# Four partial tables instead of sixteen for a scatter-add, and a tail by groups of node blocks

### Which function is being tuned?

```python
def _L3_gnn_ref(x, edge_index, edge_weight, W):
    n = x.shape[0]
    h = x @ W.T
    loop = jnp.arange(n, dtype=edge_index.dtype)
    dst = jnp.concatenate([edge_index[0], loop])
    src = jnp.concatenate([edge_index[1], loop])
    x_j = h[src] * edge_weight[src][:, None]
    return jax.ops.segment_sum(x_j, dst, num_segments=n)
...
x = _layernorm(x + _L3_gnn_ref(x, edge_index, node_vec, L3_gnn_W), axis=-1)
```

### Which lines change?

The scatter-adds of a chunk go to four tables in turn. Before each one GpSimd waits until the one before it to the same table has landed; every table has a semaphore of its own, and ScalarE and VectorE wait for all four. Only four tables are zeroed at the start. At the end the nodes' own rows are added to x ahead of the loads; the tables are loaded by seven groups of seven node blocks, all four for a group, each to a buffer of its own, and each group is summed, normalized and stored by itself, with the second half of a group's norm behind the first half of the next one.

```diff
-TABLES = 2 * CH
+TABLES = 4
...
-        sumsT = big[:, 0:2 * BLOCKS * D].rearrange("p (a b) -> p a b", a=2)
+        GD = GB * D
+        sumsT = [big[:, 0:BLOCKS * D], big[:, BLOCKS * D:2 * BLOCKS * D], hN[:, :], linN[:, :]]
...
-        w_tab = [sem(f"w_tab{j}") for j in range(2)]
+        w_tab = [sem(f"w_tab{t}") for t in range(TABLES)]
...
             for w in w_tab:
-                sp.wait_ge(w, 16 * CH * CHUNKS // 2)
-            for t in range(TABLES):
-                sp.wait_ge(t_use, t + 1)
-                sp.dma_start(sumsT[:, t % 2, :],
-                             sums_d[t].rearrange("(p b) d -> p (b d)", p=P)[:, 0:BLOCKS * D]
-                             ).then_inc(t_ld[t % 2], 16)
-
-            full_o = out[0:full, :].rearrange("(b p) d -> p b d", p=P)
-            sp.wait_ge(o_rdy, 1)
-            sp.dma_start(full_o, xv[:, 0:BLOCKS - 1, :]).then_inc(o_done, 16)
+                sp.wait_ge(w, 16 * CH * CHUNKS // TABLES)
+            sp.wait_ge(k_free, CHUNKS + 3)
+            for g in range(GROUPS):
+                part = slice(g * GD, (g + 1) * GD)
+                for t in range(TABLES):
+                    sp.dma_start(sumsT[t][:, part],
+                                 sums_d[t].rearrange("(p b) d -> p (b d)", p=P)[:, part]).then_inc(t_ld[g], 16)
+            for g in range(GROUPS):
+                lo, hi = g * GB, min((g + 1) * GB, BLOCKS - 1)
+                sp.wait_ge(o_rdy, g + 1)
+                sp.dma_start(out[lo * P:hi * P, :].rearrange("(b p) d -> p b d", p=P),
+                             xv[:, lo:hi, :]).then_inc(o_done, 16)
...
                     for r in range(CH):
-                        pool.indirect_dma_start(sums_d[j * CH + r],
+                        t = r % TABLES
+                        if not (first and j == 0 and r < TABLES):
+
+                            pool.wait_ge(w_tab[t], added[t].v)
+                            hold(pool)
+                        added[t].next(16)
+                        pool.indirect_dma_start(sums_d[t],
                                                 bass.IndirectOffsetOnAxis(ap=idxb[:, j, r:r + 1], axis=0),
                                                 sums_out[:, j, r * D:(r + 1) * D], None,
-                                                compute_op=ALU.add).then_inc(w_tab[j], 16)
+                                                compute_op=ALU.add).then_inc(w_tab[t], 16)
...
                     if not first:
-                        a.wait_ge(w_tab[j], z[j].next(16 * CH))
+                        done = z.next(16 * CH // TABLES)
+                        for w in w_tab:
+                            a.wait_ge(w, done)
                     A.copy(sums_out[:, j, :], acc[:, 2 + j, :]).then_inc(out_rdy, 1)
...
+            def norm_a(g):
+
+                part, b = slice(g * GD, (g + 1) * GD), slice(g * GB, (g + 1) * GB)
+                xg = xN[:, part]
+                v.wait_ge(t_ld[g], 16 * TABLES)
+                for table in sumsT:
+                    link(V.tensor_tensor(xg, xg, table[:, part], ALU.add))
+                m, var = nodev[:, 0, b], nodev[:, 1, b]
+                sq = msgF[:, (g % 2) * GD:(g % 2 + 1) * GD]
+                link(V.tensor_reduce(m, x3[:, b, :], X, ALU.add))
+                link(V.tensor_scalar(m, m, 1.0 / D, None, ALU.mult))
+                link(V.tensor_tensor(x3[:, b, :], x3[:, b, :], m.unsqueeze(2).to_broadcast([P, GB, D]), ALU.subtract))
+                link(V.tensor_tensor(sq, xg, xg, ALU.mult))
+                link(V.tensor_reduce(var, sq.rearrange("p (b d) -> p b d", d=D), X, ALU.add))
+                V.tensor_scalar(var, var, 1.0 / D, LN_EPS, ALU.mult, ALU.add).then_inc(n_exp, 1)
+
+            def norm_b(g):
+
+                b = slice(g * GB, (g + 1) * GB)
+                m, sd = nodev[:, 0, b], nodev[:, 2, b]
+                v.wait_ge(n_expd, n_ex.next())
+                link(V.reciprocal(m, sd))
+                V.tensor_tensor(x3[:, b, :], x3[:, b, :], m.unsqueeze(2).to_broadcast([P, GB, D]),
+                                ALU.mult).then_inc(o_rdy, 1)
+
+            for g in range(GROUPS):
+                norm_a(g)
+                if g:
+                    norm_b(g - 1)
+            norm_b(GROUPS - 1)
```

More of the change, by code:

```diff
@@ L284, in gnn @@
         idx_rdy = sem("idx_rdy")
-        t_ld = [sem(f"t_ld{j}") for j in range(2)]
-        t_use = sem("t_use")
+        t_ld = [sem(f"t_ld{g}") for g in range(GROUPS)]
         o_rdy = sem("o_rdy")
@@ L486, in _ @@
             for w in w_tab:
-                sp.wait_ge(w, 16 * CH * CHUNKS // 2)
-            for t in range(TABLES):
-                sp.wait_ge(t_use, t + 1)
-                sp.dma_start(sumsT[:, t % 2, :],
-                             sums_d[t].rearrange("(p b) d -> p (b d)", p=P)[:, 0:BLOCKS * D]
-                             ).then_inc(t_ld[t % 2], 16)
-            full_o = out[0:full, :].rearrange("(b p) d -> p b d", p=P)
-            sp.wait_ge(o_rdy, 1)
-            sp.dma_start(full_o, xv[:, 0:BLOCKS - 1, :]).then_inc(o_done, 16)
+                sp.wait_ge(w, 16 * CH * CHUNKS // TABLES)
[10 more added lines that the diff above has]
+                             xv[:, lo:hi, :]).then_inc(o_done, 16)
             sp.dma_start(out[full:N_NODES, :], xv[0:rest, BLOCKS - 1, :]).then_inc(o_done, 16)
-            sp.wait_ge(o_done, 32)
+            sp.wait_ge(o_done, 16 * (GROUPS + 1))
         @block.gpsimd
@@ L539, in _, with scatter @@
             ready = Tally()
-            with loop(pool, CHUNKS // 2, [(ready, 2)]) as i:
+            added = [Tally() for _ in range(TABLES)]
+            def scatter(first):
                 for j in range(2):
@@ L548, in _ @@
                     for r in range(CH):
-                        pool.indirect_dma_start(sums_d[j * CH + r],
+                        t = r % TABLES
[4 more added lines that the diff above has]
+                        pool.indirect_dma_start(sums_d[t],
                                                 bass.IndirectOffsetOnAxis(ap=idxb[:, j, r:r + 1], axis=0),
                                                 sums_out[:, j, r * D:(r + 1) * D], None,
-                                                compute_op=ALU.add).then_inc(w_tab[j], 16)
+                                                compute_op=ALU.add).then_inc(w_tab[t], 16)
+            scatter(True)
+            with loop(pool, CHUNKS // 2 - 1, [(ready, 2)] + [(t, 32 * CH // TABLES) for t in added]):
+                scatter(False)
         @block.scalar
@@ L654, in _ @@
             t_t = Tally(2)
-            z = [Tally() for _ in range(2)]
+            z = Tally()
             def keep_rows(j):
@@ L672, in _ @@
             pair(True, False)
-            with loop(a, CHUNKS // 2 - 2, [(t_h, 2), (t_t, 2), (z[0], 16 * CH), (z[1], 16 * CH)]):
+            with loop(a, CHUNKS // 2 - 2, [(t_h, 2), (t_t, 2), (z, 32 * CH // TABLES)]):
                 pair(False, False)
             pair(False, True)
-            node_fn(sqrt)
+            for g in range(GROUPS):
+                b = slice(g * GB, (g + 1) * GB)
+                node_fn(lambda: A.activation(nodev[:, 2, b], nodev[:, 1, b], ACT.Sqrt))
         @block.tensor
@@ L1387, in keys @@
                     if not first:
-                        v.wait_ge(w_tab[j], z[j].next(16 * CH))
+                        done = z.next(16 * CH // TABLES)
+                        for w in w_tab:
+                            v.wait_ge(w, done)
                     V.tensor_copy(idxb[:, j, :], keep).then_inc(idx_rdy, 1)
@@ L1392, in _ @@
             with loop(v, CHUNKS // 2 - 1, [(t_h, 2), (t_t, 2), (t_same, 2), (chain, 2 * 6)]
-                      + [(t, 16 * CH) for t in z] + [(t, 16) for t in relT + keyT]) as i:
+                      + [(z, 32 * CH // TABLES)] + [(t, 16) for t in relT + keyT]) as i:
                 keys(i + 1, False)
             v.wait_ge(idx_rdy, CHUNKS)
[L1397 to L1404, removed]
@@ L1405, in _ @@
-            h4 = hN[:, :].rearrange("p (g b d) -> p g b d", b=GB, d=D)
+            x4 = xN[:, :].rearrange("p (g b d) -> p g b d", b=GB, d=D)
             own = dstN[:, :].rearrange("p (g w) -> p g w", w=BANK)[:, :, 0:GB * AC].rearrange(
                 "p g (b c) -> p g b c", c=AC)[:, :, :, 0:D]
-            link(V.tensor_tensor(h4, h4, own, ALU.add))
-            layer_norm(hN[:, :])
-            v.sem_inc(o_rdy, 1)
+            link(V.tensor_tensor(x4, x4, own, ALU.add))
+            v.sem_inc(k_free, 1)
```

### What does the profiler show before the change?

The page is one execution under the profiler, slowest core; times in us unless marked ns, Lnnn a source line. Parts: engine busy times, 40 slices in busy tenths (PEclk is TensorE's granted clock), DMA queues, the critical chain, the costliest instruction groups (busy, mean ns, idle before and its releaser), DMA issues.

```text
span 14260.4 us, 168526 instructions
## 1 busy us (share of the span) xinstructions
PE 8858.8 (62%) x41027; PEld 8407.7 (59%) x41028; DVE 5765.4 (40%) x11243; ACT 1097.7 (8%) x2759; POOL 10303.7 (72%) x9743
## 2 busy tenths in 40 slices
PE   2666656677777577777677776677776544444442
PEld 2555555566666576666566666666666444444442
DVE  2443333454544344445433333333334333333334
ACT  1222221000000000000000000000000000000000
POOL 4777773777774777775577777677776688888885
PEclk9655555555555555555555555555555555555555
DMA  5333431222221222221222222222222444444444
GB/s 140 75 74 79 90 78 36 47 56 53 50 50 38 51 50 51 56 54 39 48 53 53 53 53 50 52 53 53 53 53 46 70 70 69 70 71 70 71 71 112
DMA packets 950725, 876.77 MB, mean 61 GB/s; under 512 B 566035, under 2 KB 686945, under 8 KB 946523
## 3 DMA queue, kind: packets, MB, share of 16 engines
q0 software_dynamic: 492512, 429.29, 20.6%
q1 hardware_dynamic: 458107, 446.49, 11.1%
HBM read 779.90 MB, written 95.10 MB: 61 GB/s over the span
## 4 chain that ended last, share of the span: by engine, by line
POOL 67%; issue 22%; PE 4%; DMA 3%; DVE 2%; SPq 0%; POOLq 0%; ACT 0%; ACTq 0%; DVEq 0%
POOL ring L531 36%; POOL sums L549 14%; POOL linN L531 12%; POOL hN L531 4%; DMA sums<-ring,idxb 2%; PE acc L745 2%; PE acc L720 1%; PE acc L816 0%; PE acc L713 0%; DMA big<-sums 0%; POOL big L518 0%; DVE hN L1401 0%; SPq L388 0%; DVE accS L1284 0%; SPq L389 0%
## 5 line engine op out<-in xcount | busy, mean ns | idle before, releaser
L531 POOL DMA_INDIRECT ring<-tabS,idxb x3232 | 3056.7, 946 | 1252.3 <-issue 984.8
L531 POOL DMA_INDIRECT ring<-tab,idxb x2496 | 2375.3, 952 | 1224.3 <-issue 760.1
L549 POOL DMA_INDIRECT sums<-ring,idxb x1616 | 2522.6, 1561 | 605.3 <-issue 440.3
L1141 DVE TENSOR_TENSOR hot<-sm,relC 128x1024 f32<-128x1024 f32 x1010 | 1236.5, 1224 | 3426.2 <-PE acc L760 2509.5
L756 PE MATMUL acc<-ring,hot 128*128 128x65 f32 x6464 | 1483.3, 421 | 1211.7 <-DMA ring<-tabS,idxb 1211.7
L756 PEld LDWEIGHTS acc<-ring,hot 128*128 128x128 f32 x6464 | 1409.2, 330 | 1286.9 <-issue 1286.9
L531 POOL DMA_INDIRECT linN<-tab,idxb x1776 | 1754.5, 988 | 541.6 <-issue 541.6
L745 PEld LDWEIGHTS acc<-msg,hot 128*128 128x128 f32 x9696 | 1979.5, 318 | 172.9 <-issue 172.2
L745 PE MATMUL acc<-msg,hot 128*128 128x68 f32 (+1 forms) x9696 | 2001.5, 406 | 126.3 <-DVE msg L1271 115.7
L816 PE MATMUL acc<-dstN,hot 128*128 x6464 | 1429.1, 423 | 498.5 <-DVE hot L1135 493.2
L884 PE MATMUL acc<-dstN,hot 128*128 x3232 | 741.5, 424 | 1574.2 <-DVE hot L1135 1574.2
(11 more groups left out here) (240 smaller groups left out, 6166.2 us busy)
## 6 DMA issues: line engine op xcount, KB each, us to landing
relrow<-rel_d SPq DMA_DIRECT2D x808, 256.0 KB
ring<-keyR_d SPq DMA_DIRECT2D x202, 512.0 KB, 4.9
efs<-eft_dram SPq DMA_DIRECT2D x202, 256.0 KB
ring<-tabS,idxb POOLq DMA_INDIRECT x3232
ring<-tab,idxb POOLq DMA_INDIRECT x2496, 2.5
linN<-tab,idxb POOLq DMA_INDIRECT x1776
sums<-ring,idxb POOLq DMA_INDIRECT x1616, 3.2
sums<-linN SPq DMA_DIRECT2D x16, 1568.0 KB, 17.5
```

The source lines that it names most:

```text
L531: pool.indirect_dma_start(slot(kind, j)[:, r, :], None, table, bass.IndirectOffsetOnAxis(ap=idxb[:, j, r:r + 1], axis=0)).then_inc(g_row[j ...
L549: pool.indirect_dma_start(sums_d[j * CH + r], bass.IndirectOffsetOnAxis(ap=idxb[:, j, r:r + 1], axis=0), sums_out[:, j, r * D:(r + 1) * D] ...
L1141: V.tensor_tensor(hot[:, j % 2, :].rearrange("p (s n) -> p s n", n=P), iotaS.unsqueeze(1).to_broadcast([P, CH, P]), relC[:, ds(k0, CH)].un ...
```

### How fast was the old version?

| what | value |
|---|---|
| median of 3 runs | 14236.7 us (14233.57 to 14245.86) |
| profiled execution | 14262.18 us, span 14260.4 us |
| GpSimd busy | 10303.7 us, 72% of the span |
| TensorE busy | 8858.8 us, 62% |
| VectorE busy | 5765.4 us, 40% |
| scatter-adds, L549 | 1616 of 1561 ns on average, first at 11115.1 us, last at 14128.9 us |
| HBM traffic | 779.90 MB read, 95.10 MB written |

### What did the forecast say?

The last stage was taken as bound by GpSimd before and after, with its length unchanged. From 14236.7 us, 33 us in front and 78 us behind were subtracted, giving 14126 us, range 14105 to 14165 us.

### Faster or slower?

The edit saved 0.63% of the run time.

The changed kernel takes 14149.7 us (median of 4 runs, 14143.8 to 14154.6) against 14238.1 us before: 88 us less, ratio 0.9937, 95% interval 0.9922 to 0.9952. In a second set on another occasion it was 14140.5 against 14233.5 us, 93 us less, ratio 0.9934 (0.9918 to 0.9951).

The account below looks back on a forecast made before the run.

Parts of the forecast that it names:

- 33 in front: Start: with a quarter of the zero fill, SyncE's queue is free early and the first gather starts about 33 us sooner.
- 78 behind: Tail: four tables added in seven groups, last store issued near 43 us instead of 119 us, and smaller: about 78 us less.
- nothing in the scatter stage: Last stage: waits already met, their register work hidden under the executing scatter, so it keeps its length, about 2990 us.
- the reserve of the waits: Scatter stage: a scatter lands 4.7 us after its start, 7.3 us at worst; its table is wanted again after 7.4 us.
- of about 0.55 us: Tail: each of seven pieces of a 3.43 us pass; nine such passes and small operations make about 5.4 us per group.
- The strongest rival named: Scatter stage: unhidden waits delay each of 1612 scatters by 0.13 us, adding 210 us: 14336 us; slower by over 0.2% given 0.07.

### Why was the prediction right, and where it was off?

Forecast were 111 us less, as 33 in front, 78 behind and nothing in the scatter stage; measured were 88 and 93 us less in two sets. The direction, the size and both places were right; the stage's loss was missed, and the reserve of the waits was worked out wrongly.

**The main cause is the number of tables.** The kernel before with four tables and the waits, but with its old tail, took 14145.7 us, 88 of the 93 us by which the changed kernel (14140.5 us) beats the kernel before (14233.5 us) in that set. Twelve tables fewer to zero and twelve fewer to load and add account for it.

**In front: right in size, half right in mechanism.** The step was that the zero fill has to be issued by SyncE's queue ahead of the first table store, so that the first gather starts 40 us after the last tile of the projection. With four tables it starts at 166.5 us instead of 200.6 us. With twelve spare tables zeroed again the gather went back to 198.1 us and the kernel from 14140.5 to 14173.1 us: 32.7 us, where 33 were forecast. But the issue of the fill was over 2 us after the last tile of the projection. Most of the other 38 us went to what that step left out: the DMA engines moved the fill until about 180 us, and then the table stores, 1.55 MB in small packets at 86 GB/s, until 198.0 us. With four tables these stores ran beside the projection.

**Behind: right in kind, 3 to 6 us too large, and not owed to the groups.** From the start of the last scatter-add to the end, the time fell from 131.5 to 56.9 us: 75 us where 78 were forecast (71 us counted from the 128.3 us that the same old tail took in another run). A pass of 3.43 us over 49 blocks was cut into seven pieces "of about 0.55 us"; they are 0.62 us, and a group takes 6.3 us where 5.4 were forecast. Seven groups make 6 us more, and the first group landed 0.5 us later than counted. The smaller last store gave over half of that back: from its issue to the end it is 3.3 us in place of 9.4, where about 2 us less were counted. The old tail with only four tables took 62.5 us, so the groups save 5.7 us of the 75. They hide loads and most of the store, but seven pieces of 0.62 us are 0.92 us more than one pass of 3.42 us, that is 0.15 us for each of the six instructions added, and nine passes give 8 us back. The Trainium skill, Perfetto Trace Analysis, Optimizing Scalar/DVE Operations, gives VectorE about 60 ns of access overhead for each instruction on SBUF, and about twice that in profiled latency; the trace has 0.15 us here, a little above the latter.

**The stage: a false step, and a missing term.** The step "a scatter lands 3.2 us after its instruction ends, so 4.7 us after it starts, 7.3 us at the worst" counted from the wrong end. The 3.2 us run from the start, as the chain of waits of the kernel before has it (start us, us, what):

```profile
14128.89 3.19 DMA sums<-ring,idxb
14132.14 0.35 SPq L490
```

The last scatter-add starts at 14128.89 us and ends at 14130.43; the load that waits for its landing is issued 3.25 us after its start. The Trainium skill, Perfetto Trace Analysis, DMA Instruction — SWDGE (GPSIMD), says that such an instruction ends in the profile when its descriptors are written and not when the data has moved; the trace agrees, with 1.54 us against 3.2. So the conclusion, that a table is wanted again after 7.4 us and is free by then, holds with more reserve than was thought in the median: 3.2 us and the 0.74 us that pass from a landing to the start that waits for it are 3.9 us, not 4.7. In the worst case it has hardly any: beside the row loads a landing took up to 6.5 us, with the 0.74 us 7.2 us of the 7.4. That this is so near the forecast 7.3 us is luck: there the 1.5 us of the instruction were added wrongly, the 0.74 us were left out, and the slowest landing was taken as 5.8 us. In three other runs with four tables a landing took 6.7 or 6.8 us, and there the gap before the start that waited for it grew from 0.30 to 0.36, 0.37 and 0.43 us: the reserve was used up. With two tables, where 3.7 us were to be had, the stage grew from 3024 to 3692 us.

The forecast of an unchanged stage missed 10 to 12 us. The waits alone, with sixteen tables, made it 6.9 us longer without more idle time: VectorE's one-hot build now overlaps a scatter-add by 0.50 instead of 0.41 us at some 100 places and stretches it that much more, 36.9 us in all where it was 28.3 us (39.1 and 37.4 us in the changed kernel's two sets). The addition of the nodes' own rows, put beside the scatter-adds, stretched one of them from 1.54 to 4.66 us; held back until all had landed, no scatter-add took over 2.04 us. The step that failed here is the one that looked only at GpSimd's waits and gaps ("the stage keeps its length"); the gaps did stay at 0.30 us, but the scatter-adds themselves got longer.

The sum with the measured terms: 32.7 in front, less 10 to 12 in the stage, plus 71 to 75 behind, is 92 to 97 us, against 88 and 93 measured. What is left lies within the spread of the runs. The strongest rival named, an added 0.13 us at each scatter-add and 14336 us, fell: with the waits alone the kernel took 14243.4 us, 9.8 us more than before, ratio 1.0009 (0.9999 to 1.0018).

### What carries over to other kernels?

When accumulation into HBM is spread over copies, each copy is paid twice at the ends, in zeroing (2.7 us a table here: 32.7 us for twelve) and in summing (5.5 us a table: the old tail took 128.3 us with sixteen and 62.5 us with four), and buys nothing once a copy has landed before its turn comes again. Count that reserve from the start of the scatter-add and with the slowest landing, not the median: four tables had 0.2 us to spare here at the slowest landing, in other runs nothing, and with two the kernel took 650 us more. A bulk transfer that nobody needs yet can hold up the urgent ones behind it in the same queue long after its own issue is over: look at when the urgent ones land. A fill put behind the table stores was not tried. Cutting a pass into pieces to overlap it with loads returns little where the pieces' fixed cost, times their number, is as large as the loads that they hide.

### What did the runs show of the hardware?

- A VectorE operation that is already running can hold up a scatter-add of GpSimd by almost the whole overlap: 3.12 us by the last 3.25 us of an addition with two SBUF operands, 0.38 us by the last 0.50 us of a comparison on SBUF with bf16 in and f32 out. Operations of 1.22 us with one operand in PSUM didn't lengthen it, at 200 places with 0.60 us of overlap on average. The Trainium skill, GPSIMD Engine Reference, Key points, names VectorE instructions with two SBUF inputs or in a two-port mode as in contention with GpSimd for the shared SBUF interfaces. The addition is of the first kind, and the trace agrees with its 3.12 us; whether the comparison runs in a two-port mode, no run here shows.
- The scatter-add issued together with 768 KB of row loads lands after 5.4 to 6.5 us (up to 6.8 us in the run with the own rows added late), where the median is 3.2. The timeline of the changed kernel at one such place, and the answer for that scatter-add alone; in the next two chunks it was 5.4 and 5.6 us, and between them mostly 3.1 to 3.3.

```profile
13024.51 0.33 SPq L482 DMA_DIRECT2D relrow<-rel_d  x1
13024.51 1.54 POOL L559 DMA_INDIRECT sums<-ring,idxb  x1 [0.30 <-issue]
13025.01 0.33 SPq L484 DMA_DIRECT2D ring<-keyR_d  x1
```

```profile
DMA to landing us min/median/max: 6.4/6.4/6.4
```

- SyncE's queue issued the first zero fill in 0.35 us and soon took 1.25 us for each (timeline of the kernel before, below), up to 2.9 us near the end of the 32. The table stores stood behind them in the same queue, and the seven of them took 24.9 us to issue, where each took 0.38 us in the changed kernel: a transfer that nobody needed for 11 ms held up the first layer.

```profile
115.33 0.35 SPq L388 DMA_DIRECT2D sums<-linN  x1
...
117.15 1.26 SPq L389 DMA_DIRECT2D sums<-linN  x1
...
158.01 2.92 SPq L388 DMA_DIRECT2D sums<-linN  x1
```
